# A decoder block on eight cores: 115 idle matmuls taken out of TensorE's order, those at the start kept

## What was changed

All 42 steps `fill` behind the first projections are taken out of the order table: 115 idle matmuls. `fill 7 7` in the table's first line and the 30 ahead of the table stay. No other step moves. The diff touches no other line; its core (the lines left out differ in the same way):

```diff
--- before.py
+++ after.py
@@ -100,46 +100,45 @@
...
-qwrite 2, np0 0, mx0 1 0 1 2 3, fill 2 5, kpart 1 2 7, kwrite 0 1, k2c 4, kwrite 1 2, k2m, kwrite 0 2, nt0 0 5,
-vproj 1 6, mr0 1 0 1 2 3, nc0 0 5, fill 6 7, vc 1 6, sc0 0 4 5 6 7, np0 1, mx0 2 0 1 2 3, ex0 0 0 4 5, ex0 0 1 6 7,
-ca0 0 0, qread 0, nt0 1 5, fill 6 4, mr0 2 0 1 2 3, nc0 1 5, ca0 0 1, kread 1 0, sc0 1 4 5 6 7, kread 0 0, np0 2,
...
+qwrite 2, np0 0, mx0 1 0 1 2 3, kpart 1 2 7, kwrite 0 1, k2c 4, kwrite 1 2, k2m, kwrite 0 2, nt0 0 5,
+vproj 1 6, mr0 1 0 1 2 3, nc0 0 5, vc 1 6, sc0 0 4 5 6 7, np0 1, mx0 2 0 1 2 3, ex0 0 0 4 5, ex0 0 1 6 7,
+ca0 0 0, qread 0, nt0 1 5, mr0 2 0 1 2 3, nc0 1 5, ca0 0 1, kread 1 0, sc0 1 4 5 6 7, kread 0 0, np0 2,
...
-fill 2 5, con 1 6, cex 2 2 2, cmx 3 1 3 7, cmr 3 0 4 0, cex 2 3 1, mt 0 6, fill 2 2, cv 2 1 5, mc 0 6, cnp 3 0,
-cv 2 3 5, fill 2 4, cmr 3 1 3 7, cnt 3 0 6, mh 0 0 4, cnc 3 0 6, cnp 3 1, mh 0 1 7, fill 2 3, fill 2 3, mr 0 0 4,
-cnt 3 1 6, csc 3 0 3 0, mr1 0 1 7, cnc 3 1 6, coc 2 5, cot 2 6, fill 2 7, fill 2 7, fill 2 7, cex 3 0 3, csc 3 1 7 4,
-con 2 6, cex 3 1 0, mt 1 6, fill 2 3, fill 2 3, my 0 5, cex 3 2 7, cex 3 3 4, cv 3 1 7, ms 0 5, mc 1 6, cv 3 3 7,
-mh 1 0 6, coc 3 7, mh 1 1 4, fill 3 3, p3 0, mr 1 0 6, cot 3 5, mr1 1 1 4, fill 3 7, con 3 5, my 1 4, mx_ 0, mt 2 5,
-fill 5 7, mc 2 5, ms 1 4, mh 2 0 5, mh 2 1 6, mr 2 0 5, x3t 0 7, fill 5 3, p3 1, mr1 2 1 6, x3c 0 7, my 2 6, mx_ 1,
-gg 0 7, fill 2 4, fill 2 4, ms 2 6, x3t 1 5, ow 0 4, x3c 1 5, gg 1 5, gz 0 7, p3 2, ow 1 4, fill 7 6, gz 1 5, mx_ 2,
-gp 0, x3t 2 5, fill 5 7, x3c 2 5, gg 2 5, ow 2 4, fill 2 7, xoc 4, gz 2 5, gx 0, gx 1, gp 1, gx 2, gp 2
...
+con 1 6, cex 2 2 2, cmx 3 1 3 7, cmr 3 0 4 0, cex 2 3 1, mt 0 6, cv 2 1 5, mc 0 6, cnp 3 0,
+cv 2 3 5, cmr 3 1 3 7, cnt 3 0 6, mh 0 0 4, cnc 3 0 6, cnp 3 1, mh 0 1 7, mr 0 0 4,
+cnt 3 1 6, csc 3 0 3 0, mr1 0 1 7, cnc 3 1 6, coc 2 5, cot 2 6, cex 3 0 3, csc 3 1 7 4,
+con 2 6, cex 3 1 0, mt 1 6, my 0 5, cex 3 2 7, cex 3 3 4, cv 3 1 7, ms 0 5, mc 1 6, cv 3 3 7,
+mh 1 0 6, coc 3 7, mh 1 1 4, p3 0, mr 1 0 6, cot 3 5, mr1 1 1 4, con 3 5, my 1 4, mx_ 0, mt 2 5,
+mc 2 5, ms 1 4, mh 2 0 5, mh 2 1 6, mr 2 0 5, x3t 0 7, p3 1, mr1 2 1 6, x3c 0 7, my 2 6, mx_ 1,
+gg 0 7, ms 2 6, x3t 1 5, ow 0 4, x3c 1 5, gg 1 5, gz 0 7, p3 2, ow 1 4, gz 1 5, mx_ 2,
+gp 0, x3t 2 5, x3c 2 5, gg 2 5, ow 2 4, xoc 4, gz 2 5, gx 0, gx 1, gp 1, gx 2, gp 2
```

More of the change, by code:

```diff
@@ L102 @@
 vproj 0 5, hw, kpart 1 1 7, kwrite 0 0, krest 0 1 6, qpart 2 4, krest 1 1 7, kwrite 1 1, vc 0 5, ctx 4, kpart 0 2 6,
-qwrite 2, np0 0, mx0 1 0 1 2 3, fill 2 5, kpart 1 2 7, kwrite 0 1, k2c 4, kwrite 1 2, k2m, kwrite 0 2, nt0 0 5,
-vproj 1 6, mr0 1 0 1 2 3, nc0 0 5, fill 6 7, vc 1 6, sc0 0 4 5 6 7, np0 1, mx0 2 0 1 2 3, ex0 0 0 4 5, ex0 0 1 6 7,
-ca0 0 0, qread 0, nt0 1 5, fill 6 4, mr0 2 0 1 2 3, nc0 1 5, ca0 0 1, kread 1 0, sc0 1 4 5 6 7, kread 0 0, np0 2,
-mx0 3 0 1 2 3, ex0 1 0 4 5, kread 1 1, ex0 1 1 6 7, kread 0 1, ca0 1 0, nt0 2 5, fill 2 4, pv0 0 4, qread 1,
@@ L107 @@
-mr0 3 0 1 2 3, ca0 1 1, nc0 2 5, kread 0 2, fill 2 7, pv0 1 5, oc 0 4, kread 1 2, max 4 0 4, oc 1 5, sc0 2 0 1 2 3,
-mr_ 4 0 4, kread 1 3, np0 3, qread 2, ot 0 6, ex0 2 0 0 1, nt0 3 7, max 4 1 4, on 0 6, fill 4 5, qread 3, mr_ 4 1 4,
+qwrite 2, np0 0, mx0 1 0 1 2 3, kpart 1 2 7, kwrite 0 1, k2c 4, kwrite 1 2, k2m, kwrite 0 2, nt0 0 5,
+vproj 1 6, mr0 1 0 1 2 3, nc0 0 5, vc 1 6, sc0 0 4 5 6 7, np0 1, mx0 2 0 1 2 3, ex0 0 0 4 5, ex0 0 1 6 7,
+ca0 0 0, qread 0, nt0 1 5, mr0 2 0 1 2 3, nc0 1 5, ca0 0 1, kread 1 0, sc0 1 4 5 6 7, kread 0 0, np0 2,
@@ L109 @@
+mx0 3 0 1 2 3, ex0 1 0 4 5, kread 1 1, ex0 1 1 6 7, kread 0 1, ca0 1 0, nt0 2 5, pv0 0 4, qread 1,
+mr0 3 0 1 2 3, ca0 1 1, nc0 2 5, kread 0 2, pv0 1 5, oc 0 4, kread 1 2, max 4 0 4, oc 1 5, sc0 2 0 1 2 3,
+mr_ 4 0 4, kread 1 3, np0 3, qread 2, ot 0 6, ex0 2 0 0 1, nt0 3 7, max 4 1 4, on 0 6, qread 3, mr_ 4 1 4,
 nc0 3 7, ca0 2 0, max 4 2 0, max 4 3 1, ex0 2 1 2 3, kread 0 3, mr_ 4 2 0, sc0 3 4 5 6 7, mr_ 4 3 1, ca0 2 1,
-max 5 0 2, fill 2 3, nmp 4, ex0 3 0 4 5, max 5 1 1, mr_ 5 0 2, max 5 2 3, max 5 3 0, ex0 3 1 6 7, mr_ 5 1 1, ot 1 5,
@@ L111 @@
-ca0 3 0, pv0 2 4, fill 2 2, mr_ 5 2 3, ca0 3 1, nmt 4 6, mr_ 5 3 0, oc 2 4, max 6 0 3, fill 2 7, mw 0, pv0 3 7,
+max 5 0 2, nmp 4, ex0 3 0 4 5, max 5 1 1, mr_ 5 0 2, max 5 2 3, max 5 3 0, ex0 3 1 6 7, mr_ 5 1 1, ot 1 5,
+ca0 3 0, pv0 2 4, mr_ 5 2 3, ca0 3 1, nmt 4 6, mr_ 5 3 0, oc 2 4, max 6 0 3, mw 0, pv0 3 7,
 nmc 4 6, on 1 5, mw 1, mr_ 6 0 3, max 6 1 0, sc 4 0 2, mr_ 6 1 0, max 6 2 3, ex 4 0 2, max 6 3 4, nmp 5, ot 2 5,
-sc 4 1 1, fill 2 6, oc 3 7, mr_ 6 2 3, nmt 5 6, ex 4 1 1, ot 3 7, on 2 5, sc 4 2 0, max 7 0 3, nmc 5 6, mr_ 6 3 4,
@@ L114 @@
[L114 to L117, removed]
+sc 4 1 1, oc 3 7, mr_ 6 2 3, nmt 5 6, ex 4 1 1, ot 3 7, on 2 5, sc 4 2 0, max 7 0 3, nmc 5 6, mr_ 6 3 4,
@@ L118 @@
+max 7 1 1, max 7 2 2, on 3 7, ex 4 2 0, pv 4 0 6, mw 2, mr_ 7 0 3, sc 5 0 4, max 7 3 0, ca 4, nmp 6,
+ex 5 0 4, ont 0 7, mr_ 7 1 1, nmt 6 5, pi, sc 5 1 3, mr_ 7 2 2, nmc 6 5, max 8 0 1, sc 5 2 4, mr_ 7 3 0,
+onc 0 7, pv 4 1 6, ex 5 1 3, max 8 1 2, mr_ 8 0 1, sc 6 0 0, res 0 7, oc 4 6, ex 5 2 4, mr_ 8 1 2, sc 6 1 3, max 8 2 1, mw 3, pk, ex 6 0 0, pv 5 0 4, nmp 7, ca 5, mr_ 8 2 1, ex 6 1 3, max 8 3 0, nmt 7 5, mr_ 8 3 0, pv 5 1 4,
 nmc 7 5, sc 6 2 2, ot 4 6, sum 0 7, max 9 0 0, oc 5 4, sc 7 0 3, ex 6 2 2, pv 6 0 4, ex 7 0 3, ca 6, sc 7 1 1,
@@ L121 @@
 sc 8 1 0, mr_ 9 3 1, ot 6 6, pv 7 1 7, ex 8 1 0, x2t 0 4, on 5 5, sc 8 2 3, oc 7 7, mr_ 10 0 2, mw 5, max 10 1 0,
-x2c 0 4, sc 8 3 1, ex 8 2 3, b2 0, max 10 2 4, nmp 9, fill 2 7, mr_ 10 1 0, ex 8 3 1, nmt 9 5, q2 0 7, nmc 9 5, on 6 6,
-ca 8, max 10 3 0, fill 2 3, mr_ 10 2 4, q2c 0 7, sc 9 0 2, max 11 0 1, ex 9 0 2, mr_ 10 3 0, sc 9 1 3, max 11 1 4,
+x2c 0 4, sc 8 3 1, ex 8 2 3, b2 0, max 10 2 4, nmp 9, mr_ 10 1 0, ex 8 3 1, nmt 9 5, q2 0 7, nmc 9 5, on 6 6,
+ca 8, max 10 3 0, mr_ 10 2 4, q2c 0 7, sc 9 0 2, max 11 0 1, ex 9 0 2, mr_ 10 3 0, sc 9 1 3, max 11 1 4,
 ex 9 1 3, ot 7 6, sc 9 2 2, nmp 10, sc 9 3 0, mr_ 11 0 1, mw 6, ex 9 2 2, nmt 10 5, pv 8 0 7, nmc 10 5, mr_ 11 1 4,
@@ L128 @@
 cmx 1 0 1 2 3, ex 11 0 4, sx 1, x2t 1 7, pv 10 0 6, cmr 1 0 1 2 3, x2c 1 7, q2 1 7, ot 9 5, sc 11 1 4, q2c 1 7, cnp 0,
-ex 11 1 4, cmx 2 0 1 2 3, cnp 1, sc 11 2 4, on 9 5, pv 10 1 6, fill 2 7, cmr 2 0 1 2 3, ex 11 2 4, cnt 0 5, cnt 1 7,
+ex 11 1 4, cmx 2 0 1 2 3, cnp 1, sc 11 2 4, on 9 5, pv 10 1 6, cmr 2 0 1 2 3, ex 11 2 4, cnt 0 5, cnt 1 7,
 oc 10 6, sc 11 3 4, cnc 0 5, pv 11 0 6, ex 11 3 4, cnp 2, csc 0 0 1 2 3, cnc 1 7, ca 11, b2 1, pv 11 1 6, owni,
-cex 0 0 0, ot 10 5, cnt 2 7, oc 11 6, fill 3 4, on 10 5, cex 0 1 1, ot 11 6, fill 6 4, on 11 6, cnc 2 7, cex 0 2 2,
@@ L132 @@
-ont 2 6, csc 1 7 1 0 4, fill 2 5, cex 0 3 3, onc 2 6, fill 2 3, res 2 6, cex 1 0 7, cv 0 1 5, sum 2 6, cex 1 1 1,
-cv 0 3 5, fill 2 3, cex 1 2 0, csc 2 7 3 2 1, p2 2, coc 0 5, sx 2, cex 1 3 4, b2 2, x2t 2 5, fill 2 6, cv 1 1 6,
-x2c 2 5, cex 2 0 7, cv 1 3 6, q2 2 5, fill 2 4, coc 1 6, cot 0 7, q2c 2 5, cot 1 6, con 0 7, cex 2 1 3, cmx 3 0 4 0,
-fill 2 5, con 1 6, cex 2 2 2, cmx 3 1 3 7, cmr 3 0 4 0, cex 2 3 1, mt 0 6, fill 2 2, cv 2 1 5, mc 0 6, cnp 3 0,
-cv 2 3 5, fill 2 4, cmr 3 1 3 7, cnt 3 0 6, mh 0 0 4, cnc 3 0 6, cnp 3 1, mh 0 1 7, fill 2 3, fill 2 3, mr 0 0 4,
@@ L142 @@
-gp 0, x3t 2 5, fill 5 7, x3c 2 5, gg 2 5, ow 2 4, fill 2 7, xoc 4, gz 2 5, gx 0, gx 1, gp 1, gx 2, gp 2
+cex 0 0 0, ot 10 5, cnt 2 7, oc 11 6, on 10 5, cex 0 1 1, ot 11 6, on 11 6, cnc 2 7, cex 0 2 2,
+ont 2 6, csc 1 7 1 0 4, cex 0 3 3, onc 2 6, res 2 6, cex 1 0 7, cv 0 1 5, sum 2 6, cex 1 1 1,
+cv 0 3 5, cex 1 2 0, csc 2 7 3 2 1, p2 2, coc 0 5, sx 2, cex 1 3 4, b2 2, x2t 2 5, cv 1 1 6,
+x2c 2 5, cex 2 0 7, cv 1 3 6, q2 2 5, coc 1 6, cot 0 7, q2c 2 5, cot 1 6, con 0 7, cex 2 1 3, cmx 3 0 4 0,
+con 1 6, cex 2 2 2, cmx 3 1 3 7, cmr 3 0 4 0, cex 2 3 1, mt 0 6, cv 2 1 5, mc 0 6, cnp 3 0,
```

## The program it belongs to

```python
x = x + attn(layernorm(x), W_qkv, W_o)            # 16 heads of 8, causal, ALiBi slopes
x = x + xattn(layernorm(x), ctx_768, ...)         # 16 heads over 77 context rows, then an MLP 128 -> 256 -> 128
x = x + ffn(layernorm(x), gate_w, w1, w2)         # 8 experts 128 -> 512 -> 128

# ffn: experts choose tokens
probs = softmax(einsum('BTC,CE->BTE', x, gate_w))
top_p, top_idx = top_k(probs transposed to B E T, cap=128)
h = gelu(einsum('BElC,ECH->BElH', xin, w1)); y = einsum('BElH,EHC->BElC', h, w2) * top_p
out = zeros.at[b_idx, top_idx].add(y)
```

## Baseline

| | |
|---|---|
| time, median of 3 runs | 124.23 us (124.16 to 124.66) |
| profiled execution, span of the slowest core | 122.3 us (cores: 120.0 to 122.3) |
| TensorE matmul busy | 114.5 us, 94%, 1515 matmuls |
| of them on `idle` (line 983) | 152 records, 25.7 us |
| VectorE, ScalarE, GpSimd busy | 73.8 us, 62.2 us, 38.2 us |
| share of line 983 on the chain that ended last | 16% |
| mean granted clock of TensorE | 0.986 on seven cores, 1.000 on core 1 |

### Profiler output for the unedited kernel

How to read it: one execution, slowest core, us unless ns; L and a number is a source line. 1 busy time by engine, 2 the same in 40 slices (tenths; PEclk the granted TensorE clock), 3 DMA queues, 4 the chain that set the end, 5 groups by cost and what they waited for, 6 DMA issues and landing times.

```text
span 122.3 us, 3851 instructions; the slowest of 8 cores (120.0 to 122.3 us)
## 1 busy us (share of the span) xinstructions
PE 114.5 (94%) x1515; PEld 88.3 (72%) x1515; DVE 73.8 (60%) x233; ACT 62.2 (51%) x138; POOL 38.2 (31%) x77
## 2 busy tenths in 40 slices
PE   5999899899989999999999999999999997599992
PEld 4787688658657766567666777757888977488991
DVE  5752743567849889978879114281147628482961
ACT  0427726535438668689756666825452224711310
POOL 6950173312641926630420743000002391000000
PEclk9999999999999999999999999999999999859999
DMA  1627331565269750655410000000000000000000
GB/s 34 137 83 155 100 88 39 98 188 160 89 170 256 240 155 27 142 204 176 110 63 5 5 0 5 0 5 0 0 8 3 0 0 0 5 0 0 0 0 21
DMA packets 5829, 8.48 MB, mean 69 GB/s; under 512 B 1183, under 2 KB 3727, under 8 KB 5807
## 3 DMA queue, kind: packets, MB, share of 16 engines
q0 software_dynamic: 1360, 4.48, 12.4%
q1 hardware_dynamic: 4002, 3.41, 11.0%
q10 hardware_dynamic: 450, 0.35, 1.4%
HBM read 7.58 MB, written 0.66 MB: 67 GB/s over the span
## 4 chain that ended last, share of the span: by engine, by line
PE 88%; DVE 5%; issue 4%; ACT 1%
PE bank L983 16%; PE bank L1176 7%; PE bank L1347 6%; PE bank L987 6%; PE bank L1158 6%; PE bank L1339 5%; PE bank L1247 4%; PE bank L1263 3%; PE bank L1135 3%; PE bank L1225 3%; PE bank L1049 3%; PE bank L1099 3%; PE bank L1081 2%; PE bank L1148 2%; PE bank L1138 2%
## 5 line engine op out<-in xcount | busy, mean ns | idle before, releaser
L983 PE MATMUL bank<-idle 128*128 128x256 bf16 x152 | 25.7, 300 | 1.3 <-DVE idle L767 1.3
L816 DVE TENSOR_REDUCE nmax<-bank 128x1 f32<-128x384 f32 (+1 forms) x32 | 19.2, 619 | 5.3 <-PE bank L1140 5.1
L983 PEld LDWEIGHTS bank<-idle 128*128 128x128 bf16 x152 | 15.3, 109 | 5.8 <-issue 1.4
L656 ACT ACTIVATE prob<-bank 128x512 f32<-128x512 f32 x28 | 16.3, 597 | 4.7 <-PE bank L1158 4.5
L551 POOL TENSOR_TENSOR rstd<-veps,neghalf 128x2 f32<-128x2 f32 (+1 forms) x8 | 5.5, 689 | 24.0 <-DVE veps L760 23.9
L801 DVE TENSOR_REDUCE nmax<-bank 128x4 f32<-128x1024 f32 (+1 forms) x8 | 7.3, 953 | 7.9 <-PE bank L1057 7.9
L546 POOL TENSOR_SCALAR_AFFINE_SELECT prob<-prob 128x512 f32<-128x512 f32 x8 | 5.1, 639 | 18.6 <-ACT prob L656 18.6
L694 ACT ACTIVATE prob<-bank 77x512 f32<-77x512 f32 x16 | 8.7, 594 | 4.0 <-PE bank L1251 4.0
L1158 PE MATMUL bank<-Qs,Ks 77*128 77x128 bf16 x112 | 10.4, 219 | 0.0
L1339 PE MATMUL bank<-xownT,mw_sb 128*128 128x128 f32 x64 | 9.3, 298 | 0.2 <-issue 0.2
L1176 PE MATMUL bank<-prob,Vs 128*32 128x128 f32 x224 | 9.3, 279 | 0.0
(11 more groups left out here) (169 smaller groups left out, 230.3 us busy)
## 6 DMA issues: line engine op xcount, KB each, us to landing
mw_sb<-in_mw POOLq DMA_DIRECT2D x8, 512.0 KB, 5.3
Ks<-k_scr SPq DMA_DIRECT2D x8, 144.0 KB
Qs<-q_scr SPq DMA_DIRECT2D x4, 144.0 KB
late_sb<-in_late SPq DMA_DIRECT2D x1, 390.0 KB, 4.9
k_scr<-kparts SPq DMA_DIRECT2D x6, 64.0 KB, 2.0
x_sb<-in_x SPq DMA_DIRECT2D x2, 128.0 KB, 3.4
before_sb<-in_before POOLq DMA_DIRECT2D x1, 256.0 KB, 4.0
q_scr<-qparts SPq DMA_DIRECT2D x3, 64.0 KB, 3.0
```

What stands on the lines that cost most here:

```text
L656: act.activation(prob[n % PRB][:, i * S:(i + 1) * S], ps[k][:], ACT.Exp).then_inc(s_exp, 1)
L816: dve.tensor_reduce(nmax[n - NG][:, i:i + 1], ps[k][:, 0:key_blocks(n) * P], AX.X, ALU.max, negate=True)\
L983: pe.matmul(bank[:, 0:W], idle[:, 0:P], idle[:, 0:W], start=True, stop=True)
```

## Measured

Faster: a run takes 4.8% less time than it did.

The kernel after takes 118.36 us, the median of 4 runs (117.59 to 118.94), against 124.24 us, the median of 4 runs (124.16 to 124.66). The ratio is 0.952, interval 0.948 to 0.957: 5.9 us less. The forecast was 122.1 us, with 119.6 as the lower end.

The account below looks back on a forecast made before the run. TensorE was taken to work almost without a gap, its order table deciding when. From 124.2 us, savings of 2.7, 1.1 and 0.3 (4.1) and 2.0 back for the clock gave 122.1 us, range 119.6 to 126.5.

Parts of the forecast that it names:

- The price of an idle matmul, 0.11 us: On the chain of waits, six idle matmuls take 0.66 us, so each removed one hid 0.11 us.
- 60% of the 4.5 us between 66 and 91 us is saved: 41 idle matmuls stand in this stretch; removing them was to save 2.7 us, as ScalarE's exponents bound some places.
- one plain cost and one covered wait: Six idle matmuls before the products at 87.10 us look like plain cost; five at 93.38 us stand where TensorE waits anyway.
- A quarter of the 4.4 us before 66 us is saved: The 40 idle matmuls before 66 us were to give 1.1 us, since VectorE's maxima set that pace.
- 0.3 us from the 34 in the tail: The 34 idle matmuls after 91 us stand mostly in chains of short steps; removing them gives 0.3 us in all.
- The clock gives 2.0 us back: Without idle matmuls TensorE's clock falls more or earlier, mainly between 91 and 100 us, costing 2.0 us of the gain.
- Its first half: One spell at 1.2 GHz more, or an earlier one, from 91 to 100 us, perhaps a short one elsewhere.
- The second half: The added or earlier clock falls cost TensorE time, 2.0 us in all.
- The forecast's 1.7 us for one fall: One spell at half clock costs 1.7 us of TensorE's time, from mean clock 0.986 over a 122.3 us span.
- the clock's term: The 2.0 us that clock falls were to add back to the time after the idle matmuls' 4.1 us saving.

## Review

### Why the direction was right and the size was not

**The main cause.** The kernel is faster because TensorE, which goes through its order one step at a time, no longer executes idle matmuls where it sets the pace. Most of it is 41 of them between 66 and 91 us: with these alone put back the kernel took 122.2 us instead of 117.9, and in the trace of one core, ahead of any fall of its clock, the stretch grew by 3.9 us.

**The price of an idle matmul, 0.11 us.** Right. The step behind six of them came 0.66 us earlier, and the kernel with all 42 idle steps put back, with their waits for the bank but no matmul in them, took 118.0 us.

The Trainium skill, in "TensorE: Matmul & The Clock Gate", section "Wait — 56ns, not 53.3ns?", puts back-to-back matmuls at the warm clock N / 2.4 GHz plus about 2.5 ns apart, an estimate of 109 ns for 256 columns. The chain of waits before, with 0.66 us for six, agrees.

**60% of the 4.5 us between 66 and 91 us is saved, since ScalarE's exponents bound some places.** Too small: 3.9 us, 86%. ScalarE did not set the pace there. Almost every removed matmul moved what came behind it by its full length, except nine near 70 us, 1.0 us, where TensorE then waited 0.2 us for ScalarE and 0.6 us for VectorE. The reading was made at two places of the timeline, one plain cost and one covered wait, and averaged. Going from one idle step to the next would have shown that nearly all were of the first kind: what the following step needed had been ready long before.

**A quarter of the 4.4 us before 66 us is saved, since VectorE's maxima set the pace.** Right in size, 1.2 us, by luck, for the reason was wrong. Between 36 and 64 us stood 12 of the 40, 1.3 us, and they were saved nearly in full: the trace of core 1 shows no wait of TensorE there without them. The 28 ahead of 36 us gave nothing on that core, and what took the gain back was not VectorE but the transfer of the stacked queries and keys. After the change TensorE waits for it for 1.0 to 2.9 us on five of eight cores, before it on one, for 0.6. On the three cores without the wait they gave 0.6 to 1.7 us.

**0.3 us from the 34 in the tail.** Right within its size: 0.1 us by the trace with these alone put back. They stand in a chain of short steps of VectorE, GpSimd and ScalarE, and became waits.

**The clock gives 2.0 us back.** Wrong as a term of the sum, and it is the step that failed most. Its first half held: without the idle matmuls the clock falls on more cores, 22 of 32 after and 28 of 32 with the bank waits alone, against 48 of 104 in the runs of the kernel before that went with the experiments. The second half, that these falls cost more than before, did not. With the 34 of the tail alone put back the kernel should by this term have been 1.7 us faster, and it was not: 118.9 us (ratio 0.960, 0.952 to 0.968) against 117.9. A fall costs only what TensorE does at 1.2 GHz on the path. After, on two of the three cores that fell in the profile, it starts at 94.8 and 95.7 us, while TensorE is in the experts' first 24 products, behind which it waits for VectorE anyway. From the timelines after, core 6, which fell at 94.8 us:

```profile
94.34 4.54 PE L1338 MATMUL bank<-xownT,mw_sb 128*128 128x128 f32 x24 [0.40 <-issue]
99.65 0.40 PE L1357 MATMUL bank<-identb,prparts 128*128 128x128 bf16 x4 [0.77 <-DVE prparts L936]
```

and core 1, which did not:

```profile
94.42 2.92 PE L1338 MATMUL bank<-xownT,mw_sb 128*128 128x128 f32 x24 [0.40 <-issue]
99.72 0.40 PE L1357 MATMUL bank<-identb,prparts 128*128 128x128 bf16 x4 [2.38 <-DVE prparts L936]
```

The 24 products take 1.62 us longer, the wait behind them is 1.61 us shorter, and the transposes start 5.3 us after the products' start on both. The fall costs nothing. Before, it came behind that wait, on the experts, where TensorE sets the pace: seven of eight cores of the profiled execution needed 1.5 us longer than the eighth from the gate's last exponents to the end, and in the 13 executions with the experiments cores that fell had a median span of 121.6 us, the others 120.2. The forecast's 1.7 us for one fall was near that. So cores 5 and 6 traded a fall that had to be paid for a free one, and four more that had paid did not fall at all after. But core 0 still fell behind the wait, for twice as long as before, and paid 3.0 us, which is why it is the slowest with 117.0 us although it was ahead of all others at 95 us. On that core the clock took 1.5 us more than before, much as forecast. The time goes by the slowest core, and only one execution of the kernel after has a trace, so what the clock gave or took over all its runs is not shown.

**The sum.** Forecast: -2.7 -1.1 -0.3 +2.0 = -2.1 us. Measured: -3.9 -1.2 -0.1 = -5.2 us by the traces of one core, and -5.9 as the chip's time. Of the 3.8 us between forecast and result 1.1 are thus the idle matmuls, the middle above all. The other 2.7 are the clock's term: where 2.0 us were to come back, all that is not idle matmuls took off another 0.7. How that splits is open. In the profiled execution the clock gave 1.5 us back on six cores, changed nothing on one and took 1.5 on the slowest, and the cores reach the first late exponents up to 2.5 us apart after, with the transfer.

The Trainium skill, in "TensorE: Matmul & The Clock Gate", Part 1, section "What's actually happening", says that the clock gate has two states only, half and full. The windows here agree: 0.50 and 1.00, and figures between them only where a window holds both.

### What to carry to other kernels

An idle matmul is free only where the next step of TensorE still waits for something when it ends. Go from one to the next in the timeline and compare the end of what the next step needs with the idle matmul's start; an average over two places is no estimate. A fallen clock is priced where it falls: at nothing ahead of a long wait (0.4 us where it reached past the wait), at 1.5 us for a fall of 3.4 us and 3.0 for one of twice that length where TensorE sets the pace. So fill the wait ahead of that stretch rather than the stretches that are busy anyway. And look at every core: a saving ahead of a transfer is taken back on the cores on which the transfer comes late, and the slowest core sets the time.

### What was not expected of the hardware

Between 16 and 90 us the clock never fell on the slowest core of the profiled execution after, though all idle matmuls there were gone: in this execution it needed none of them. Behind the wait of 2.4 us in the experts, core 0 stayed at 1.2 GHz from about 98 to 105 us although it was busy all that time, twice as long as the fall of before, which took 3.4 us. And the same wait made the clock fall on some cores and not on others: core 1 took it at 1.000 in both profiles. With 16 idle matmuls in it, and the 34 of the tail in place, 30 of 32 cores stayed up.
